# 256 rows of table 22 picked by TensorE, and SP's 256 rows moved to table 0

**Trace summary.** The page is one execution under the profiler, slowest core; times in us unless marked ns, Lnnn a source line. Parts: engine busy times, 40 slices in busy tenths (PEclk is TensorE's granted clock), DMA queues, the critical chain, the costliest instruction groups (busy, mean ns, idle before and its releaser), DMA issues.

```text
span 144.1 us, 1689 instructions
## 1 busy us (share of the span) xinstructions
PE 94.9 (66%) x282; PEld 45.4 (31%) x282; DVE 24.6 (17%) x54; ACT 20.4 (14%) x42; POOL 97.3 (68%) x109
## 2 busy tenths in 40 slices
PE   0685787828871877566887828727459658388892
PEld 0215333313330432131333313313134133227771
DVE  2400211101110101110111101112010111104440
ACT  0400111101110110110111101111010111102441
POOL 2777777777777777777777777777777777773000
PEclk9999999996999559985569997899955999969999
DMA  3999952452135545665242442343513621233010
GB/s 82 333 277 340 156 64 55 48 64 56 47 49 56 52 54 54 51 53 72 48 48 60 49 65 51 42 72 47 55 51 55 41 71 57 50 64 40 23 33 22
DMA packets 9022, 10.83 MB, mean 75 GB/s; under 512 B 2906, under 2 KB 7379, under 8 KB 9011
## 3 DMA queue, kind: packets, MB, share of 16 engines
q0 software_dynamic: 3264, 6.69, 33.7%
q1 hardware_dynamic: 4624, 3.80, 8.8%
q10 hardware_dynamic: 1123, 0.23, 0.8%
HBM read 10.45 MB, written 0.26 MB: 74 GB/s over the span
## 4 chain that ended last, share of the span: by engine, by line
POOL 62%; issue 21%; PE 9%; DMA 3%; ACT 2%; DVE 1%; ACTq 0%
POOL emb L181 62%; PE first_layer L273 3%; PE first_layer L246 3%; PE mlp L291 2%; DMA emb<-in_L_rec_tables,row_idx 2%; DMA first_cat<-in_r_cat_features 2%; ACT late_t L426 1%; ACT h L430 1%; PE final L285 1%; PE turn L238 0%; PE turn L264 0%; ACT emb_t L422 0%; PE final L299 0%; ACT y L435 0%; DVE h L377 0%
## 5 line engine op out<-in xcount | busy, mean ns | idle before, releaser
L181 POOL DMA_INDIRECT emb<-in_L_rec_tables,row_idx x101 | 95.3, 943 | 30.8 <-issue 30.8
L246 PE MATMUL first_layer<-emb_t,w 128*128 128x512 f32 x96 | 60.0, 757 | 16.6 <-ACT emb_t L422 16.6
L238 PE MATMUL turn<-ident,emb 128*128 128x128 f32 x96 | 18.8, 329 | 21.2 <-DMA emb<-in_L_rec_tables,row_idx 21.2
L367 DVE TENSOR_TENSOR emb_sum<-turn,emb_sum 128x512 f32<-128x512 f32 x23 | 15.9, 691 | 93.5 <-ACT emb_t L422 93.5
L246 PEld LDWEIGHTS first_layer<-emb_t,w 128*128 128x128 f32 x96 | 19.5, 225 | 38.5 <-issue 19.3
L422 ACT COPY emb_t<-turn 128x512 f32<-128x512 f32 x24 | 14.0, 585 | 104.7 <-PE turn L238 104.7
L238 PEld LDWEIGHTS turn<-ident,emb 128*128 128x128 f32 x96 | 13.6, 168 | 41.8 <-DMA emb<-in_L_rec_tables,row_idx 35.5
L273 PE MATMUL first_layer<-late_t,w 128*128 128x128 f32 x32 | 5.4, 291 | 1.2 <-ACT late_t L426 0.8
L273 PEld LDWEIGHTS first_layer<-late_t,w 128*128 128x128 f32 x32 | 4.2, 191 | 2.9 <-ACT late_t L426 2.9
L221 PE MATMUL first_layer<-num_t,w_num 13*128 13x512 f32 x4 | 3.8, 1096 | 0.8 <-DVE num_t L350 0.8
L387 DVE TENSOR_TENSOR emb_sum<-turn,emb_sum 128x128 f32<-128x128 f32 x8 | 2.3, 291 | 6.7 <-ACT late_t L426 6.6
(11 more groups left out here) (36 smaller groups left out, 18.6 us busy)
## 6 DMA issues: line engine op xcount, KB each, us to landing
emb<-in_L_rec_tables SPq DMA_DIRECT2D x256, 0.5 KB
w<-in_L_rec_W SPq DMA_DIRECT2D x2, 1152.0 KB, 12.1
emb<-in_L_rec_tables,row_idx POOLq DMA_INDIRECT x101, 3.4
w<-in_L_rec_W SPq DMA_DIRECT2D x1, 768.0 KB, 5.3
w<-in_L_rec_W SPq DMA_DIRECT2D x1, 256.0 KB, 3.2
out<-y SPq DMA_DIRECT2D x4, 64.0 KB, 1.5
w<-in_L_rec_W ACTq DMA_DIRECT2D x1, 128.0 KB
cat_sb<-in_r_cat_features ACTq DMA_DIRECT2D x1, 52.0 KB
```

The lines of the kernel that those rows point to most:

```text
L181: nc.gpsimd.indirect_dma_start(emb[:, t, c, :], None, rows, bass.IndirectOffsetOnAxis(ap=index, axis=0)).then_inc(landed, 16)
L238: mm = nc.tensor.transpose(turn[t % 2][:, chunk(c)], emb[:, t, c, :], ident[:, :])
L246: mm = nc.tensor.matmul(first_layer[k][:, :], w1[:, t, chunk(k)], emb_t[:, t % SLOTS, :], start=False, stop=False, skip_group_check=True)
L367: nc.vector.tensor_tensor(emb_sum[:, :], turn[t % 2][:, :], emb_sum[:, :], ALU.add).then_inc(added, 1)
```

**Old kernel.**

| what | value |
|---|---|
| time, median of 3 runs | 145.58 us (144.86 to 146.63) |
| profiled execution: its time, its span | 145.9 us, 144.1 us |
| TensorE busy | 94.9 us (66%) |
| VectorE busy | 24.6 us (17%) |
| ScalarE busy | 20.4 us (14%) |
| GpSimd busy | 97.3 us (68%) |
| GpSimd's "issue" gaps before its gathers | 30.8 us |
| mean granted TensorE clock | 0.882 of full |
| DMA, mean over the span | 75 GB/s |

**Computes.**

```python
emb = jax.vmap(lambda tab, idx: tab[idx])(tables, cat_features)      # (26, 512, 128)
emb_btd = jnp.transpose(emb, (1, 0, 2))
wide_num = jax.nn.relu(numerical @ w_wide + b_wide)
cat_sum = jnp.sum(emb_btd, axis=1)
linear_output = cat_sum + wide_num
x = jnp.concatenate([numerical, emb_btd.reshape(numerical.shape[0], T * D)], axis=1)
x = jax.nn.relu(x @ W1 + b1)
x = jax.nn.relu(x @ W2 + b2)
dnn_output = x @ W3 + b3
return jax.nn.sigmoid(dnn_output + linear_output)
```

**Modification.** Another home for 512 rows.

- SP's two tiles are now chunks 2 and 3 of table 0. Their row numbers are multiplied by 512 on VectorE, and SP addresses the table in bytes, with new registers for each batch of 32 rows. Table 0 is taken by TensorE fourth from last in the body (`ORDER`).
- Chunks 2 and 3 of table 22 are gathered by no one. SP loads the whole table 22 into SBUF in 13 DMAs, the later eleven between its row DMAs. For each of 49 blocks of table rows VectorE compares the 256 wanted row numbers with the block's row numbers (a matrix of ones and zeros, `hot`), and TensorE multiplies the block by it, adding up in one PSUM bank. The blocks are spread over steps 2 to 21 of the body, between a table's transposes and its product. The result is multiplied by W1 and added to the sum near the end of the body.
- GpSimd then has 100 gathers: 92 of the body and 8 late ones. It waits for tables by a count of five tiles.

```diff
-AHEAD = 2
-BY_SYNC = [(14, 3), (24, 3)]
+AHEAD = 5
+BY_SYNC = [(0, 2), (0, 3)]
+PICK_TABLE = 22
+PICK_FROM = 2
+PICK_RING = 6
+PICK_STEPS = (2, 22)
+PICK_PIECE = 4
+ROWS_A_PIECE = 20
...
+    ORDER = [*range(1, BODY - 3), 0, *range(BODY - 3, BODY)]
...
+    BODY_TILES = [(0, 0)] + [(t, c) for t in ORDER for c in range(CH) if (t, c) != (0, 0) and not elsewhere(t, c)]
...
+    row_bytes = tables.bitcast(U8).rearrange("t v d -> t (v d)")
...
+        def load_piece(eng, i):
+            lo, hi = i * PICK_PIECE, (i + 1) * PICK_PIECE
+            if hi <= PER:
+                eng.dma_start(block_rows[:, lo:hi, :],
+                              tables[PICK_TABLE, 0:PER * P, :].rearrange("(p j) d -> p j d", j=PER)[:, lo:hi, :]
+                              ).then_inc(blocks_loaded[i], 16)
+            else:
+                eng.dma_start(block_rows[0:REST, PER, :], tables[PICK_TABLE, PER * P:V, :]).then_inc(blocks_loaded[i], 16)
...
-            for t, c in BY_SYNC:
-                q = t * CH + c
-                for lo in range(0, P, REGS):
-                    sp.load(row_regs, cat_int[q:q + 1, lo:lo + REGS])
-                    for i, reg in enumerate(row_regs):
-                        row = sp.snap(reg, min_val=0, max_val=V - 1)
-                        sp.dma_start(emb[lo + i:lo + i + 1, t, c, :], tables[t, bass.ds(row, 1), :]
-                                     ).then_inc(fetched[t, c], 16)
+            sp.wait_ge(bytes_ready, 1)
+            batches = [(t, c, lo) for t, c in BY_SYNC for lo in range(0, P, REGS)]
+            for n, (t, c, lo) in enumerate(batches):
+                regs = [sp.alloc_register(f"at{c}_{lo + i}") for i in range(REGS)]
+                sp.load(regs, cat_byte[t * CH + c:t * CH + c + 1, lo:lo + REGS])
+                for i in range(REGS):
+                    at = sp.snap(regs[i], donate=True, min_val=0, max_val=(V - 1) * ROW)
+                    sp.dma_start(emb[lo + i:lo + i + 1, t, c, :].bitcast(U8), row_bytes[t:t + 1, bass.ds(at, ROW)]
+                                 ).then_inc(fetched[t, c], 16)
+                    done = n * REGS + i + 1
+                    if done % ROWS_A_PIECE == 0 and done // ROWS_A_PIECE + 1 < PIECES:
+                        load_piece(sp, done // ROWS_A_PIECE + 1)
+                del at, regs
...
+            def pick_block(j):
+                if j % PICK_PIECE == 0:
+                    pe.wait_ge(blocks_loaded[j // PICK_PIECE], 16)
+                pe.wait_ge(hot_ready, j + 1)
+                n = P if j < PER else REST
+                mm = nc.tensor.matmul(pick_bank[:, 0:PW], block_rows[0:n, j, :], hot[0:n, j % PICK_RING, :],
+                                      start=(j == 0), stop=(j == PER))
+                mm.then_inc(hot_used, 1)
...
-            for t in range(BODY):
-                turn_table(t)
-                sum_table(t)
+            for step in range(BODY):
+                turn_table(step)
+                for j in blocks(step):
+                    pick_block(j)
+                sum_table(step)
+                if step == BODY - 2:
+                    sum_picked()
...
+            def hot_block(j):
+                if j >= PICK_RING:
+                    dve.wait_ge(hot_used, j - PICK_RING + 1)
+                nc.vector.tensor_scalar(hot[:, j % PICK_RING, :], pick_row[:, :], row_no[:, j:j + 1], None, ALU.is_equal
+                                        ).then_inc(hot_ready, 1)
```

More of the change, by code:

```diff
@@ L7 @@
 I32 = mybir.dt.int32
+U8 = mybir.dt.uint8
 ALU = mybir.AluOpType
@@ L28, in build, with elsewhere, by_pool, width @@
     TILES = LATE * CH
-    WHOLE = 16 * CH
-    assert B == CH * P and D == P and H2 == P and KH == 2 and T * CH <= P and W1_CUTS[-1] == T
+    PER = V // P
+    REST = V - PER * P
+    BLOCKS = PER + 1
+    ROW = D * 4
+    PW = (CH - PICK_FROM) * P
+    PC = PICK_FROM * P
+    PIECES = PER // PICK_PIECE + 1
+    assert 0 < REST <= P and PER % PICK_PIECE == 0
+    assert B == CH * P and D == P and H2 == P and KH == 2 and T * CH <= P and W1_CUTS[-1] == T
+    ORDER = [*range(1, BODY - 3), 0, *range(BODY - 3, BODY)]
+    assert len(ORDER) == BODY and all(t == 0 for t, c in BY_SYNC)
+    def elsewhere(t, c):
+        return (t, c) in BY_SYNC or (t == PICK_TABLE and c >= PICK_FROM)
+    BODY_TILES = [(0, 0)] + [(t, c) for t in ORDER for c in range(CH) if (t, c) != (0, 0) and not elsewhere(t, c)]
+    def by_pool(t):
+        return sum(not elsewhere(t, c) for c in range(CH))
+    def width(t):
+        return PC if t == PICK_TABLE else B
+    def blocks(step):
+        lo, hi = PICK_STEPS
+        return range((step - lo) * BLOCKS // (hi - lo), (step + 1 - lo) * BLOCKS // (hi - lo)) if lo <= step < hi else range(0)
     rows = tables.rearrange("t v d -> (t v) d")
+    row_bytes = tables.bitcast(U8).rearrange("t v d -> t (v d)")
     ctx = ExitStack()
@@ L56, in build @@
         cat_row = sb("cat_row", [T * CH, P])
-        cat_int = sb("cat_int", [T * CH, P], I32)
+        cat_byte = sb("cat_byte", [T * CH, P], I32)
         base = sb("base", [P, T, CH], I32)
@@ L83, in build @@
         y = sb("y", [P, CH, D])
+        block_rows = sb("block_rows", [P, BLOCKS, D])
+        pick_cat = sb("pick_cat", [P, PW], I32)
+        pick_lim = sb("pick_lim", [P, PW])
+        pick_neg = sb("pick_neg", [P, PW])
+        pick_row = sb("pick_row", [P, PW])
+        row_int = sb("row_int", [P, BLOCKS], I32)
+        row_no = sb("row_no", [P, BLOCKS])
+        hot = sb("hot", [P, PICK_RING, PW])
+        pick_t = sb("pick_t", [P, PW])
         first_layer = [bank(f"first_layer{k}") for k in range(KH)]
@@ L90, in build @@
         wide_bank, vec_bank = final
+        pick_bank = mlp[1]
         first_loaded = sem("first_loaded")
@@ L107, in build @@
         rows_ready = sem("rows_ready")
-        ints_ready = sem("ints_ready")
+        bytes_ready = sem("bytes_ready")
         fetched = {tile: sem(f"fetched{tile[0]}_{tile[1]}") for tile in BY_SYNC}
+        pick_cat_loaded = sem("pick_cat_loaded")
+        blocks_loaded = [sem(f"blocks_loaded{i}") for i in range(PIECES)]
+        row_int_ready = sem("row_int_ready")
+        row_no_ready = sem("row_no_ready")
+        pick_steps = sem("pick_steps")
+        hot_ready = sem("hot_ready")
+        hot_used = sem("hot_used")
+        pick_copied = sem("pick_copied")
+        pick_added = sem("pick_added")
         num_turned = sem("num_turned")
@@ L115, in build @@
         wide_ready = sem("wide_ready")
-        gathered = [sem(f"gathered{t}") for t in range(BODY)]
+        gathered = {t: sem(f"gathered{t}") for t in ORDER}
         turned = sem("turned")
@@ L138, in build @@
         SMALL = 7
-        def by_pool(t):
-            return sum((t, c) not in fetched for c in range(CH))
+        def load_piece(eng, i):
[6 more added lines that the diff above has]
+                eng.dma_start(block_rows[0:REST, PER, :], tables[PICK_TABLE, PER * P:V, :]).then_inc(blocks_loaded[i], 16)
         block = ctx.enter_context(nc.Block())
@@ L152, in _ @@
                              ).then_inc(loaded, 16)
-            row_regs = [sp.alloc_register(f"row{i}") for i in range(REGS)]
-            sp.wait_ge(ints_ready, 1)
-            for t, c in BY_SYNC:
-                q = t * CH + c
-                for lo in range(0, P, REGS):
-                    sp.load(row_regs, cat_int[q:q + 1, lo:lo + REGS])
-                    for i, reg in enumerate(row_regs):
-                        row = sp.snap(reg, min_val=0, max_val=V - 1)
-                        sp.dma_start(emb[lo + i:lo + i + 1, t, c, :], tables[t, bass.ds(row, 1), :]
-                                     ).then_inc(fetched[t, c], 16)
+                if i == 0:
+                    sp.dma_start(pick_cat[:, :], cat[PICK_TABLE, PC:B].partition_broadcast(P)).then_inc(pick_cat_loaded, 16)
+                if i == 1:
+                    load_piece(sp, 0)
+                    load_piece(sp, 1)
+            sp.wait_ge(bytes_ready, 1)
[11 more added lines that the diff above has]
+                del at, regs
             for c in range(CH):
@@ L178, in _ @@
                            channel_multiplier=0).then_inc(base_ready, 1)
+            nc.gpsimd.iota(row_int[:, 0:PER], pattern=[[1, PER]], base=0, channel_multiplier=PER
+                           ).then_inc(row_int_ready, 1)
+            nc.gpsimd.iota(row_int[:, PER:BLOCKS], pattern=[[1, 1]], base=PER * P, channel_multiplier=1
+                           ).then_inc(row_int_ready, 1)
             def gather(t, c, index, landed):
@@ L189, in _, with pace @@
             gp.wait_ge(rows_ready, 1)
-            for t in range(BODY):
[L191 to L203, removed]
+            landed = 0
+            last_tile = {t: max(k for k, tile in enumerate(BODY_TILES) if tile[0] == t) for t in ORDER if t != 0}
+            ends = sorted((k, t) for t, k in last_tile.items())
+            def pace(k, landed):
+                while landed < len(ends) and ends[landed][0] <= k - AHEAD:
+                    landed += 1
```

(90 more changed lines are left out.)

**After the run.** Change in run time: +3.2%.

The kernel after takes 150.03 us (median of 10 runs, 148.86 to 151.92), the kernel before 144.98 us in the runs taken with it. The ratio is 1.0316, 95% interval 1.027 to 1.0362: slower by about 3%. Some executions of a kernel are slower than its others by 1 to 2% for no reason that lies in the kernel; the ratio leaves them out, so it is not quite the quotient of the two medians. The profiled execution took 149.21 us; its span is 147.4 us against 144.1.

A forecast was written before the change was run, and what follows sets the result against it. GpSimd's gathers were taken to bound the body; three fewer at 1.25 us each save 3.75 us, with the additions mostly off this path: 145.6 - 3.75, about 141.8 us, range 138.2 to 147.

The forecast's parts named there:

- the price put on SP's rows: SP's row DMAs: with half of the gap between issues gone, SP ends near 100 us at no cost, held for likelier.
- A late SP: SP's rows for table 0: if byte addresses save no register work, SP ends near 130 us, time about 160 us.
- by about 110 us: Table 0 in the body: needs all 256 of SP's rows by about 110 us, with eleven table pieces between them.
- The 3.75 us for three gathers fewer in the body: GpSimd's gathers in the body: 92 instead of 95, so the last landing comes 3 x 1.25 = 3.75 us earlier.
- The picks: TensorE's 49 picking products: 0.38 us each, 18.5 us in all, swallowed by its 16.6 us idle before W1 products.
- the higher clock that the prediction had guessed at: TensorE in the body: perhaps a higher granted clock with the picks filling its idle time; no size given.
- The eight late tiles: Late tiles, eight instead of seven: still land before TensorE reaches them; the last was transposed only at 138.67 us before.

**Why the prediction was wrong, and where it was right.**

The prediction was 141.8 us, faster with 68%; the kernel took 150.03 us, slower. The main cause is that SP's 256 rows come too late for the place that table 0 was given. The last was issued at 116.0 us and landed at 118.7, while TensorE stood ready for it from about 113.8 us on. TensorE idled for 5.0 us, ran table 0's work at a granted clock of 0.66, and transposed the body's last table at 129.0 us instead of 124.0. With the second of SP's two tiles filled by one plain DMA instead, while SP still issued all it had issued, the kernel took 143.83 us, 6.2 us less. That was with 128 rows that were not the wanted ones; with the right rows, and table 0 moved to the end of the body, it took 146.82 us.

**The step that failed** is the price put on SP's rows: "With half of the gap between issues gone it ends near 100 us and costs nothing". Before the change SP issued its 256 rows over 126 us, 0.49 us a row, though one issue lasts only 0.23. Half of the rest gone leaves 0.36 us a row and, from the old first row at 7.5 us, an end near 100 us; for the eleven table pieces between the rows that sum has no time. A late SP had been named as a danger, but only for the case that byte addresses save nothing (SP near 130 us, 160 us in all), and the likelier case was put at no cost.

The average of 0.49 us was taken as if the whole of it were per-row work that byte addresses could shorten. It held seven of the eight loads of row numbers into registers, 2.1 us each, which stay whatever the form of the address; all eight are 17 us. The per-row part did what was hoped, from 0.42 to 0.32 us. But 82 us of rows, 17 us of loads, 5 us for eleven table pieces and some 3 us of slow rows, from a start at 8.8 us, end at 116 us. That is 0.41 us a row on average, not 0.36, and the first row came at 10.9 us, not 7.5, because SP was busy issuing the large loads ahead of it, three of them new, until 8.7 us.

Two runs show that SP's own issue time is the lateness. With four of the eight register loads left out (128 rows then not the wanted ones) the last row was issued 4.0 us earlier and the kernel took 143.42 us; with the pieces issued by ScalarE it was issued 3.1 us earlier and the kernel took 144.44 us. In both, TensorE still waited 1.4 to 1.7 us for SP, but its clock stayed at 1.00.

The Trainium skill ("DMA: Bandwidth & Descriptors", "Issuing engines are not separate DMA queues") says that spreading DMA issues over several engines saves only the sequencer's time, usually small beside the DMA. For one DMA the trace agrees: a piece took SP 0.46 us to the next row and 3.6 us to land. But SP had 267 rows and pieces to issue one after the other and TensorE waited for the last, and there the sum of them counted: moving eleven off SP was worth about 5 us.

**The bound "by about 110 us"**, by which table 0 was said to need its rows, was near: TensorE came to table 0 at 113.2 us where SP did not hold it, and at 111.8 with GpSimd's waits gone too.

**The 3.75 us for three gathers fewer in the body** (1.25 us each, taken to start without a gap) were mis-sized. The body's last gather started only 0.6 us earlier, at 120.9 us instead of 121.5. GpSimd was held twice, 2.1 us before 17.2 and 1.2 us before 23.2 us, where its usual gap is 0.3, until earlier gathers had landed. In the first 20 us they took a median of 7.3 us to land against 6.3 before, with the table's first pieces and the broadcast row numbers beside W1. Both kernels ask for a landing five gathers back, but the new order asks for it first at the ninth gather after the first, the old one at the twelfth, when the large loads were further on. Which of the two counts for more was not tried. This loss was partly hidden behind SP's: skipping the two waits alone gave 148.42 us, with an interval that overlaps the kernel after; skipping them with TensorE's wait for SP also gone took a further 2.2 us off 143.83, to 141.6 us. With the waits gone the body's last gather landed 3.4 us earlier than before, near the 3.75.

**The picks**, the 49 products that stand in for 256 gathered rows, were expected to cost 18.5 us and to be swallowed by TensorE's idle time. That they would hardly touch the time was right; their price was too low. It came from 757 ns, the mean of one row of the profile, halved for half the columns; but a W1 product is two such rows (96 for 24 tables with two halves each), and a pick is two as well (98 for 49). TensorE was busy with the picks for 28.0 us. Its idle time before the W1 products took up 13.9 us of it (16.6 us fell to 2.7), and the W1 products themselves took 10.1 us less (60.0 us fell to 49.9), about 1 us of that because table 22's are half as wide and the rest, by estimate, at the higher clock that the prediction had guessed at: 0.954 on average against 0.882.

**That 141.6 us with both waits gone meets the forecast of 141.8 is partly luck.** The gathers gave 3.4 us; TensorE, full with picks and products at the end of the body, came to the last table 0.8 us later behind its last landing than in the kernel before; and the rest of the kernel was 1.7 us shorter, since the body's last W1 products took 1.98 us instead of 3.68. The sum had neither of the last two. The eight late tiles cost nothing, as expected: no transpose of theirs waited for a gather.

**What to carry to other kernels.**

An average over a long stream of small issues is not a price per issue: take it apart into what repeats per item, what comes per batch (register loads) and what else the engine is asked to do, and only then ask what the change can shorten. When work is moved to an engine with a slow stream of its own, put its consumer after the measured last landing, not after the hoped one; a consumer that came 5.0 us too soon lost the wait and 1.3 us of clock behind it, one that came 1.4 or 1.7 us too soon lost the wait alone. And a wait that paces a producer is free only as long as landings are quick: adding loads at the start, or splitting the order, can make it bite.

**What the hardware showed unexpectedly.**

- Loading 32 addresses into registers on SP took 2.06 to 2.15 us each time, as long as six and a half row DMAs at 0.32 us.
- While the large loads of the start were under way, issues took SP longer: the third and fourth load of W1 took 0.55 and 4.2 us to issue, where the first two took 0.42 and 0.44, and single row DMAs, 228 ns in the median, took up to 0.7 us there and, at the most in each, 0.8 to 3.6 us in the six kernels of the experiments (3.6 with half of the register loads).
- TensorE's granted clock after 5.0 us of waiting was 0.66 over 4.3 us (between the 1.2 and the 2.4 GHz level), against 1.00 (2.4 GHz) for the same products where it had not waited, and where it had waited 1.4 or 1.7 us.
- VectorE's 49 comparisons, SBUF to SBUF, did not hold GpSimd up visibly: a gather took a median of 944 ns before and after, at most 947 before and 1047 after. The Trainium skill ("SBUF — State Buffer", "SBUF: two separate sides") warns that some VectorE operations lock GpSimd out of the port through which it writes its descriptors. Here at most the rise of the mean, 943 to 948 ns, 0.5 us over 99 gathers, could be that; whether these comparisons are among the operations meant, no run here shows.
